# First weight parts ahead of the first logits, and VectorE's routing spread over thirteen steps of the second dense block

**Profiler page.** The page is one execution under the profiler, slowest core; times in us unless marked ns, Lnnn a source line. Parts: engine busy times, 40 slices in busy tenths (PEclk is TensorE's granted clock), DMA queues, the critical chain, the costliest instruction groups (busy, mean ns, idle before and its releaser), DMA issues. The chain is left out here.

```text
span 2240.8 us, 44805 instructions
## 1 busy us (share of the span) xinstructions
PE 2009.4 (90%) x15568; PEld 1336.7 (60%) x15568; DVE 1632.4 (73%) x3690; ACT 1142.3 (51%) x2189; POOL 792.9 (35%) x645
## 2 busy tenths in 40 slices
PE   6989998889998985898999988867999998889998
PEld 3646565555655554677777777654655665555655
DVE  6786676667884774888888888746677676666885
ACT  3543234563322444888888888832342334563322
POOL 3435760005660552332222223211233761003761
PEclk9999999999999996999999999967999999999999
DMA  5551108992222762111111110042110116993220
GB/s 175 206 179 62 59 32 166 214 215 70 58 59 74 258 226 89 40 43 42 42 42 45 45 51 25 11 164 94 43 60 21 57 33 131 211 214 104 60 61 23
DMA packets 253640, 213.26 MB, mean 95 GB/s; under 512 B 158972, under 2 KB 217412, under 8 KB 253472
## 3 DMA queue, kind: packets, MB, share of 16 engines
q1 hardware_dynamic: 230432, 173.19, 27.9%
q0 software_dynamic: 18432, 21.07, 3.3%
q10 hardware_dynamic: 4608, 16.78, 1.8%
HBM read 93.37 MB, written 113.25 MB: 92 GB/s over the span
## 5 line engine op out<-in xcount | busy, mean ns | idle before, releaser
L793 PE MATMUL ffn_gu<-ffn_x_hi,w_cut 128*128 128x512 bf16 x1920 | 616.2, 383 | 5.5 <-ACT ffn_sg L615 3.1
L615 ACT ACTIVATE ffn_sg<-ffn_gu 128x512 f32<-128x512 f32 x240 | 143.1, 597 | 541.4 <-PE ffn_gu L793 541.3
L1845 ACT ACTIVATE scan_arena<-scan_ps 128x512 bf16<-128x512 f32 (+4 forms) x640 | 329.4, 579 | 77.6 <-PE scan_ps L1915 50.0
L793 PE MATMUL ffn_gu<-ffn_x_lo,w_cut 128*128 128x512 bf16 x960 | 367.4, 383 | 0.0
L529 POOL DMA_INDIRECT ffn_arena<-ys,ffn_r_idx x192 | 205.3, 1069 | 456.0 <-DMA ys<-ffn_slot_temps 365.8
L833 PE MATMUL ffn_out<-w_cut,ffn_h_hi 128*128 128x256 bf16 x1920 | 329.7, 274 | 17.9 <-DVE ffn_h_lo L1158 17.3
L1143 DVE TENSOR_TENSOR ffn_su<-ffn_sg,ffn_gu 128x512 f32<-128x512 f32 x240 | 164.8, 687 | 213.0 <-PE ffn_gu L793 204.7
L793 PEld LDWEIGHTS ffn_gu<-ffn_x_hi,w_cut 128*128 128x128 bf16 x1920 | 190.8, 99 | 212.4 <-issue 11.8
L833 PE MATMUL ffn_out<-w_cut,ffn_h_lo 128*128 128x256 bf16 x960 | 263.0, 274 | 0.0
L1915 PE MATMUL scan_ps<-scan_arena 128*128 128x128 bf16 x2688 | 239.4, 221 | 13.5 <-ACT scan_arena L1845 9.5
L521 POOL DMA_INDIRECT xs<-ffn_arena,ffn_r_idx x192 | 197.8, 1030 | 129.7 <-issue 85.2
(11 more groups left out here) (266 smaller groups left out, 3777.3 us busy)
## 6 DMA issues: line engine op xcount, KB each, us to landing
ys<-ffn_slot_temps SPq DMA_DIRECT2D x128, 256.0 KB, 3.0
xs<-ffn_arena ACTq DMA_DIRECT2D x32, 512.0 KB, 2.7
cols<-qkv_cols SPq DMA_DIRECT2D x32, 384.0 KB, 2.5
ffn_slot_temps<-ffn_w_dram SPq DMA_DIRECT2D x12, 768.0 KB, 4.4
rows<-qkv_rows SPq DMA_DIRECT2D x32, 256.0 KB, 2.9
fast_rows<-rows SPq DMA_DIRECT2D x32, 256.0 KB, 2.8
fast_cols<-cols SPq DMA_DIRECT2D x28, 256.0 KB, 2.7
ffn_slot_temps<-down_s_dram SPq DMA_DIRECT2D x16, 384.0 KB, 3.5
```

The costliest lines, as they stand in the source:

```text
L615: nc.scalar.activation(sg[:, f % 2, :], g_ps[f % 2][:, :], ACT.Silu)\
L793: ins = nc.tensor.matmul(out[:, :], w(v, f, a, kk), xp[:, b.j, kk, :], start=(kk == 0 and n == 0), stop=(kk == KK - 1 and n == 2))
L1845: return nc.scalar.activation(out, in_, ACT.Copy, scale=scale)
```

**Starting point.**

| what | value |
|---|---|
| median of 3 runs | 2241.48 us (2241.04 to 2242.69) |
| the profiled execution's own time, and its span | 2242.53 us, 2240.8 us |
| TensorE matmul busy | 2009.4 us (90%) |
| VectorE busy | 1632.4 us (73%) |
| ScalarE, GpSimd busy | 1142.3 us (51%), 792.9 us (35%) |
| mean granted TensorE clock | 0.972 |
| second FFN part: the index write (L1126) starts | 1709.68 us |
| second FFN part: VectorE's extra work of step 12 (L988) starts | 1727.57 us |
| second FFN part: the twelve MAX8 of step 0 (L1090) | 1678.89 to 1680.10 us |

**Task.**

```python
logits = x @ gate_weight.T
probs = softmax(logits, axis=-1)
top_vals, top_idx = top_k(probs, 8)
renorm = top_vals / clip(sum(top_vals), 1e-12)
num_keep = minimum(sum(cumsum(renorm) < 0.8) + 1, 8)      # shown in one line
rw = top_vals * (arange(8) < num_keep)
rw = rw / clip(sum(rw), 1e-12)
combine = sum(one_hot(top_idx, 32) * rw[..., None], axis=1)
for w_gu, w_d, ce in experts:
    g, u = split(x @ w_gu.T, 2)
    out += (silu(g) * u) @ w_d.T * ce[:, None]
```

**Modification.** At the start of the first FFN part, ScalarE's and VectorE's halves of splitting weight chunk 0 move: ScalarE's ahead of the copies of the transposed input, VectorE's ahead of the maximum over the first logits. In the second dense block of both FFN parts the routing work of VectorE, which stood in steps 0, 2, 3 and 5 to 8, is cut into smaller pieces and put into steps 0 to 7, 9 to 12 and 14. TensorE's three parts of the routing (`ROUTE_AT`) move from steps 5 to 7 to steps 9 to 11, so that the indices are written in step 12 instead of step 7. The third block's normalisation moves from 12 to 13, its transposes from 13 to 15 and the steps behind it by one or two. On GpSimd the third block's root moves ahead of the wait for the indices, and its two `x_low` from behind the third tile's scatters to behind the second's.

```diff
-        DENSE_AT = (None, 15, 13, 9, 9)
+        DENSE_AT = (None, 15, 15, 9, 9)
...
+            root(dense_preps[2])
             pool.wait_ge(idx_ready, 1)
             pool.wait_ge(zeroed, 16 * NZERO)
             for k in range(RT):
                 scatter(k)
-                for i, a in ((2, 0), (3, 6)):
+                for i, a in ((2, -1), (3, 6)):
                     if k == a:
                         root(dense_preps[i])
                     if k == a + 2:
...
-                        if f == (22, 21, 23, 23)[nxt - 1]:
+                        if f == (22, 23, 23, 23)[nxt - 1]:
                             comb_turned(p.dense)
...
+            cut_high(0)
             half_turned(dense_preps[0], 0)
             half_turned(dense_preps[0], 1)
-            cut_high(0)
             exps(blocks[0])
...
-            ROUTE_AT = {5: rank, 6: bases, 7: table}
+            ROUTE_AT = {9: rank, 10: bases, 11: table}
...
                 own.done(V.memset(pad[:, :], 0.0))
-                for tt in range(RT):
+
+            def route_best(half):
+                for tt in range(half * RT // 2, (half + 1) * RT // 2):
                     own.done(V.max(r_vals[:, tt, :], r_probs[:, tt, 0:EXPERTS]))
                 own.settle()
...
+            def route_match(half):
+                for tt in range(half * RT // 2, (half + 1) * RT // 2):
+                    own.done(V.match_replace(r_rest[:, tt, :], r_want[:, tt, :], r_probs[:, tt, :], 0.0))
+                own.settle()
...
+            def route_weights():
+                dve.wait_ge(chosen_ready, 1)
                 own.link(V.tensor_scalar(r_tot[:, :], r_tot[:, :], 0.5, None, ALU.mult))
                 own.link(V.tensor_tensor(s.comb[:, :, :], s.comb[:, :, :], bcast(r_tot[:, :], EXPERTS), ALU.mult))
...
-            def route_slots():
-                dve.wait_ge(rank_read, 1)
-                own.link(V.tensor_tensor(s.key[:, :, :], s.key[:, :, :], chosen[:, :, :], ALU.mult))
-                for tt in range(RT):
+            def route_slots(half):
+                if half == 0:
+                    dve.wait_ge(rank_read, 1)
+                    own.link(V.tensor_tensor(s.key[:, :, :], s.key[:, :, :], chosen[:, :, :], ALU.mult))
+                for tt in range(half * RT // 2, (half + 1) * RT // 2):
                     own.done(V.max(s.slots[:, tt, :], s.key[:, tt, :]))
                 own.settle()
+                if half == 1:
+                    route_indices()
...
             normalize(p0)
+            cut_low(0)
             less_max(p0)
-            cut_low(0)
             probabilities(p0)
...
-                {0: [(route_probabilities,)], 2: [(route_choose,)], 3: [(route_match,)], 5: [(route_tiles,)],
-                 6: [(route_keys,)], 7: [(route_slots,)], 8: [(route_table,)], 9: [(moments, p2)],
-                 12: [(normalize, p2)], 15: [(less_max, p2)], 16: [(probabilities, p2)], 17: [(choose, p2)],
-                 18: [(combine_weights, p2)], 19: [(cut_weights, p2)]},
+                {0: [(route_probabilities,)], 1: [(route_best, 0)], 2: [(route_best, 1)], 3: [(route_shares,)],
+                 4: [(route_choose,), (route_want,)], 5: [(route_match, 0)], 6: [(route_match, 1)],
+                 7: [(route_chosen,)], 8: [(moments, p2)], 9: [(route_tiles,)], 10: [(route_keys,)],
+                 11: [(route_slots, 0)], 12: [(route_slots, 1), (route_table,)], 13: [(normalize, p2)],
+                 14: [(route_weights,)], 17: [(less_max, p2)], 18: [(probabilities, p2)], 19: [(choose, p2)],
+                 20: [(combine_weights, p2)], 21: [(cut_weights, p2)]},
```

More of the change, by code:

```diff
@@ L938, in dense @@
                             logits(p)
-                        if f == (22, 21, 23, 23)[i]:
+                        if f == (22, 23, 23, 23)[i]:
                             turn_comb(nxt)
@@ L1088, in route_probabilities, with route_shares, route_want, route_chosen @@
                 own.done(V.memset(pad[:, :], 0.0))
-                for tt in range(RT):
+            def route_best(half):
+                for tt in range(half * RT // 2, (half + 1) * RT // 2):
                     own.done(V.max(r_vals[:, tt, :], r_probs[:, tt, 0:EXPERTS]))
                 own.settle()
+            def route_shares():
+                over_total(r_tot[:, :], r_vals[:, :, :])
+                own.link(V.tensor_tensor(r_cum_a[:, :, 4:], r_vals[:, :, :], bcast(r_tot[:, :], TOPK), ALU.mult))
             def route_choose():
-                chosen_of(r_vals, r_tot, r_cum_a, r_cum_b, r_keep, r_kept)
-            def route_match():
-                matched(RT, r_want, r_keep, r_kept, r_tot, r_rest, r_probs, s.comb)
+                for src_, dst_, d in ((r_cum_a, r_cum_b, 1), (r_cum_b, r_cum_a, 2), (r_cum_a, r_cum_b, 4)):
+                    own.link(V.tensor_tensor(dst_[:, :, 4:], src_[:, :, 4:], src_[:, :, 4 - d:4 + TOPK - d],
+                                             ALU.add))
+                own.link(V.tensor_scalar(r_keep[:, :, :], r_cum_b[:, :, 3:3 + TOPK], THRESHOLD, None, ALU.is_lt))
+                own.link(V.tensor_tensor(r_kept[:, :, :], r_vals[:, :, :], r_keep[:, :, :], ALU.mult))
+            def route_want():
+                own.link(V.tensor_scalar(r_want[:, :, :], r_keep[:, :, :], -1.0, None, ALU.add))
+                own.link(V.tensor_tensor(r_want[:, :, :], r_kept[:, :, :], r_want[:, :, :], ALU.add))
+                own.done(V.tensor_reduce(r_tot[:, :], r_kept[:, :, :], AX.X, ALU.add))
+            def route_match(half):
+                for tt in range(half * RT // 2, (half + 1) * RT // 2):
+                    own.done(V.match_replace(r_rest[:, tt, :], r_want[:, tt, :], r_probs[:, tt, :], 0.0))
+                own.settle()
+            def route_chosen():
+                over(r_tot[:, :])
+                own.link(V.tensor_tensor(s.comb[:, :, :], r_probs[:, :, 0:EXPERTS], r_rest[:, :, 0:EXPERTS],
+                                         ALU.subtract))
                 V.tensor_scalar(chosen[:, :, :], s.comb[:, :, :], 0.0, None, ALU.is_gt).then_inc(chosen_ready, 1)
+            def route_weights():
+                dve.wait_ge(chosen_ready, 1)
                 own.link(V.tensor_scalar(r_tot[:, :], r_tot[:, :], 0.5, None, ALU.mult))
@@ L1117, in route_keys, with route_indices @@
                                 ALU.add).then_inc(rank_read, 1)
-            def route_slots():
-                dve.wait_ge(rank_read, 1)
-                own.link(V.tensor_tensor(s.key[:, :, :], s.key[:, :, :], chosen[:, :, :], ALU.mult))
-                for tt in range(RT):
+            def route_slots(half):
[3 more added lines that the diff above has]
+                for tt in range(half * RT // 2, (half + 1) * RT // 2):
                     own.done(V.max(s.slots[:, tt, :], s.key[:, tt, :]))
                 own.settle()
+                if half == 1:
+                    route_indices()
+            def route_indices():
                 own.link(V.tensor_scalar(absent[:, :, :], s.slots[:, :, :], 0.0, NOWHERE, ALU.is_equal, ALU.mult))
```

**Outcome.** The edit hardly moved the run time (-0.31%).

The kernel takes 2234.54 us, median of 10 runs (2231.92 to 2238.06), where the kernel before took 2241.43 us in 10 runs (2240.23 to 2244.66): a ratio of 0.9969 with a 95% interval from 0.9961 to 0.9976, 6.9 us less. The profiled execution took 2233.83 us.

The account below looks back on a forecast made before the run. TensorE was taken to bound the dense blocks, so only its stops could be won: 1.2 (start) + 1.2 + 1.2 (first stops) + 2.4 (second stop) + 2 (half clock) = 8 us less, 2233.5 us, range 2229.5 to 2239.

Parts of the forecast that it names:

- The start: Start of the kernel, TensorE idle 2.42 us for the first weight part: about 1.2 us won, limited by VectorE's combine-weights chain.
- The first stop of each part: Step 2 of the second dense block, 2.63 and 2.17 us: about 1.2 us won in each as the MAX8 leave step 0.
- The second stop: Second dense block of the first FFN part, behind the long choice and matching: goes whole, 2.4 us.
- Half clock behind the stops: Matmuls at half speed after stops in the second dense blocks, about 1.5 us each: two partly won, 2 us.
- the sum of 8 us: Whole kernel: 1.2 + 1.2 + 1.2 + 2.4 + 2 us won, giving 2233.5 us.
- The indices five steps, 18.8 us, later: GpSimd's 96 scatters also delayed, but its waits of 10 and some 3.5 us swallowed: last scatter only about 4 us later.
- The strongest way to a slower kernel: GpSimd's waits not swallowed: pairs' loads 18.8 us later, TensorE waits some 6 us per part, about 2246 us; slower 0.07.

**Why the prediction came out right, and where it was off.**

It gave 2233.5 us, and 2234.54 us were measured. The main cause is the forecast one. VectorE had the routing of three sparse blocks crowded into the first four steps of the second dense block, which it enters late; TensorE stopped for the low parts of the hidden values, for 5.0 us in the first FFN part and 2.4 us in the second; in the kernel after it stops for 2.6 and 1.0 us. With the start alone changed the kernel took 2239.76 us, and with the routing spread as well, and what moves with it, 2235.53 us (both with the sparse rows loaded untransposed): 4.2 us are the routing. The rest is the start, 1.1 us in the trace, and what executions differ by.

The terms of the sum, as they were put:

- The start, 1.2 us, limited by VectorE's chain to the combine weights and not by the 2.42 us that TensorE idled: 1.1 us in the trace. Right, and so was the limit: TensorE now waits 0.67 us for the end of that chain.
- The first stop of each part shortened by the 1.2 us that the twelve MAX8 take: right in the second part (2.17 to 1.00 us), wrong in the first (2.63 before and after). This is the step of the prediction that failed: it took VectorE's own work as what sets the end of both stops, and so the pass behind the MAX8 as of fixed length. In the first part GpSimd's subtraction of 2.12 us sets it, and did so in the kernel before: the pass ended 0.55 us behind it there. After the change the subtraction runs from 150.52 us, and the pass that now starts at 150.87 us takes 2.32 us instead of 1.15 and again ends 0.55 us behind it. With GpSimd's subtractions moved out of these steps the pass took 0.68 us and the stop 1.00 us. The Trainium skill says on its page "SBUF — State Buffer", section "SBUF: two separate sides", that VectorE, in an instruction with two inputs in SBUF (the on-chip memory) as this pass has, and GpSimd, in one that reads SBUF, share a pair of ports that the first of them holds for its whole instruction while the other is blocked; the subtraction starts first here, and the pass ends 0.55 us behind its end, which agrees.
- The second stop, behind the choice and the matching, gone: right, 2.36 us in the first part. The reason given, that these pieces are long, was not the right one. With the choice and the matching whole, the latter 4.4 us of VectorE in one step, but put into steps 4 and 5, no second stop came and the median was 0.8 us higher, within the noise; with the same pieces in steps 1 to 3 there were stops of 1.4 to 1.6 us and 3.1 us more. What counts is that VectorE has caught up by then: ahead of steps 4 and 5 it had stood idle for 2.2 us, and in steps 1 to 3 it found no idle time. TensorE needs a low part only two steps on, and an overrun of one step is taken up there.
- Half clock behind the stops, 2 us: 3.5 us in the pair of traces (what the two blocks won, 4.0 and 3.3 us, less what their stops lost, 2.4 and 1.4 us), a term that was sized too low for this pair. The granted clock bears it out: 0.98 over each block before and 1.00 after, about 1.7 us in each. With the MAX8 back in step 0 the second part lost 3.0 us, of which 1.3 us were the stop. But the first part's share is not a property of the kernel: behind the same stop of 2.63 us the clock fell in some executions and not in others. That the sum of 8 us was near the 6.9 us is partly luck: this term's excess met the 1.2 us that did not come.
- The indices five steps, 18.8 us, later and the last scatter 4 us later, with time to spare: nearly right. In the second part TensorE is 8.7 us ahead by step 12, so the indices came 10.2 us later by the trace's time, which is about 18.8 us later in the block's steps. With GpSimd's waits gone (10.0 to 0.0 us for the transposed input, 3.6 to 0.0 us for the variance) the last scatter came 7.4 us sooner (1858.6 to 1851.2 us), so only 1.3 us later in steps. The first loads of the pairs were issued 5.4 us sooner (1860.69 to 1855.29 us), 13.4 us ahead of their use instead of 16.7. The strongest way to a slower kernel, late pairs, did not come about: the first pairs waited for nothing new. Only in the first part a later pair waited 0.75 us for its rows.

What stays open: how much of the 6.9 us is clock. Single traces differ by up to 4 us in a stretch that no kernel here changed. The granted clock averaged over whole executions hardly moved, 0.9733 over ten of the kernel after and 0.9731 over fifty of the kernel before: in time that is 0.7 us, give or take 0.9 us, and not the 3.5 us of the two blocks. Such an average also counts stretches in which TensorE had nothing to do, so the split of the medians into stops and clock isn't settled.

**What to carry to other kernels.**

Look step by step at where the helping engine is behind before cutting its work into pieces: an engine that enters a stage late needs empty steps first, and then takes a piece longer than a step without harm if its consumer runs two steps behind. Work taken out from ahead of a pass is won only if nothing else, here a second engine's instruction, sits where the pass will now land. A queue that serves in order ties loads together: moving one consumer's work later holds up every load that stands behind it.

**What the runs showed of the hardware.**

A stop of TensorE can cost more than itself, and not always. In the second part, stops of 2.2 to 2.3 us were followed by a stretch at half clock in all three kernels that had one (the kernel before, the kernel with the start alone changed, the one with the MAX8 back in step 0; about 1.7 us each), and stops of 1.0 us in none of five. In the first part the same 2.63 us were followed by one in four of seven kernels, and the 2.36 us in the only kernel that had them. All of these are one execution each. A stop that slows TensorE may also let its producer catch up: with half clock behind the first stop, the second stop was 0.89 us, and 2.36 us where the clock had not fallen (one execution of each).

An instruction can be stretched by one of another engine: a subtraction of VectorE that took 0.68 us alone took 2.32 us when it began 0.35 us behind one of GpSimd.
